# Six buffers of gathered rows in two stages of a graph network, and a reordered tail of the weighted stage

### What is the reference?

```python
# third layer: weighted sum of source rows
msgs = feat[src_idx] * affine[:, None]
agg = segment_sum(msgs, dst_idx, num_segments=feat.shape[0])
out = concatenate([feat, agg], axis=-1) @ mlp_w.T + mlp_b
# fourth layer: messages
node_feat = _mlp(x, W_node, b_node, g_node, beta_node)
edge_feat = _mlp(edge_attr, W_edge, b_edge, g_edge, beta_edge)
message = _mlp(concatenate([x[row], x[col], edge_feat], axis=1), W_msg, b_msg, g_msg, beta_msg)
out = segment_sum(message, col, num_segments=n) + node_feat
# around each layer
x = layernorm(x + layer(x))
```

### Which lines change?

Both gather stages get six buffers; the two new ones of each lie in spare memory and in `work[0]` (message stage) or `work[3]` (weighted stage). The stray row gets a tile of its own. In the weighted stage the sixth group waits for the transposes that read `work[3]`, and in the message stage for the masks that use `work[0]`. Two further semaphores are reused for the new buffers, so the counts waited for are worked out for each buffer. In the tail the third chunk's product is issued before the loop, and later ones one chunk earlier than before. The row of ones is written by ScalarE in seven pieces in groups 4 to 10 of the message stage instead of by GpSimd.

```diff
--- before.py
+++ after.py
@@ -182,6 +182,7 @@
         big, big2, big3 = second(GE), second(GE), second(GE)
         eaT = [second(2 * P, bf16)[0:KE, :].rearrange("p (h e) -> p h e", h=2) for i in range(2)]
         qwin = [second(3 * F, bf16) for i in range(2)]
+        rows += [r.rearrange("p (u f) -> p u f", f=F) for r in (second(U * F), work[0][:, 0:U * F])]
 
         third = Carve(0, 4 * ARENA)
         wadj = third(NB * PB).rearrange("p (b n) -> p b n", n=PB)
@@ -192,6 +193,8 @@
         woh = [third(U * P).rearrange("p (u n) -> p u n", n=P) for i in range(2)]
         er_out = third(GE)
         weaT = [third(2 * P, bf16)[0:KE, :].rearrange("p (h e) -> p h e", h=2) for i in range(2)]
+        wrows += [r.rearrange("p (u f) -> p u f", f=F) for r in (third(U * F), work[3][:, 0:U * F])]
+        stray_row = third(F)
         EPC = 8
         assert NG % EPC == 0
         fourth = [0]
@@ -1435,9 +1438,18 @@
                             turn(NCH + c - 1)
 
 
-        NROW = 4
+        NROW = 6
         summed, acc_done, added = sem("summed"), sem("acc_done"), sem("added")
-        gathered = [sem(f"gathered{i}") for i in range(NROW)]
+        gathered = [sem(f"gathered{i}") for i in range(4)] + got[0:2]
+        GOT = [0] * 4 + [(ROUNDS - 1) * NGATH // 3 * (16 * U)] * 2
+        assert (ROUNDS - 1) * NGATH % 3 == 0
+
+        def w_gathered(k):
+            r = k % NROW
+            return GOT[r] + (k // NROW + 1) * (16 * U)
+
+        W_GATHERED = [GOT[r] + -(-(NWG - r) // NROW) * (16 * U) for r in range(NROW)]
+        M_GATHERED = [-(-(NG - r) // NROW) * (16 * U) for r in range(NROW)]
         k_link = sem("k_link")
         eaT_ps, eaT_sb, er_ps = sem("eaT_ps"), sem("eaT_sb"), sem("er_ps")
         er_relu, er_stat, est_done = sem("er_relu"), sem("er_stat"), sem("est_done")
@@ -1518,20 +1530,18 @@
                     eng.wait_ge(l_idx, n + 1)
                     eng.sem_inc(loop_gate, 1)
                     eng.indirect_dma_start(
-                        out=wrows[NROW - 1][:, 0, :], out_offset=None, in_=table[:, :],
+                        out=stray_row, out_offset=None, in_=table[:, :],
                         in_offset=bass.IndirectOffsetOnAxis(ap=l_idx_sb[:, 0:1], axis=0)).then_inc(ws_rows, 16)
                 for k in range(NWG):
                     if k >= NROW:
                         eng.wait_ge(summed, k - NROW + 1)
                     elif k == NROW - 1:
-                        eng.wait_ge(l_sum, S * (ROUNDS + 1))
+                        eng.wait_ge(nd_bias, 2)
                     eng.sem_inc(loop_gate, 1)
                     for u in range(U):
                         eng.indirect_dma_start(
                             out=wrows[k % NROW][:, u, :], out_offset=None, in_=table[:, :],
                             in_offset=bass.IndirectOffsetOnAxis(ap=idx_all[:, WFIRST + k, u:u + 1], axis=0)).then_inc(gathered[k % NROW], 16)
-                eng.wait_ge(nd_read, NCH)
-                nc.gpsimd.memset(spare[F:F + 1, :], 1.0)
 
             @block.sync
             def _(eng):
@@ -1774,7 +1784,7 @@
                         eng.wait_ge(l_hot, n + 1)
                         eng.wait_ge(l_acc, n + 1)
                         eng.wait_ge(ws_rows, i * 16 + 16)
-                        nc.tensor.matmul(sum_ps, wrows[NROW - 1][:, 0, :], woh[1][:, 0, :], start=True, stop=True).then_inc(l_sum, 1)
+                        nc.tensor.matmul(sum_ps, stray_row, woh[1][:, 0, :], start=True, stop=True).then_inc(l_sum, 1)
                     eng.wait_ge(l_acc, S * (ROUNDS + 1) + 1)
 
                 def build_tile(t):
@@ -1814,7 +1824,7 @@
                     eng.wait_ge(gathot_up, HOT0 + k + 1)
                     if k:
                         eng.wait_ge(acc_done, k)
-                    eng.wait_ge(gathered[k % NROW], (k // NROW + 1) * (16 * U))
+                    eng.wait_ge(gathered[k % NROW], w_gathered(k))
                     for u in range(U):
                         last = nc.tensor.matmul(sum_ps[:, 0:WIN], wrows[k % NROW][:, u, :], woh[k % 2][:, u, 0:WIN], start=u == 0, stop=u == U - 1)
                     last.then_inc(summed, 1)
@@ -1868,14 +1878,14 @@
                         last = nc.tensor.matmul(ps67[:, j, 0:F], newT[c % 2][0:F, j * P:(j + 1) * P], mat("Wsrc"), start=True, stop=True)
                     last.then_inc(p_pmm, 1)
 
-                result_product(0)
-                result_product(1)
+                for c in range(3):
+                    result_product(c)
                 eng.wait_ge(er_relu, NG)
                 eng.wait_ge(eaT_sb, NG)
                 for c in range(NCH):
                     turn_result(c)
-                    if c + 2 < NCH:
-                        result_product(c + 2)
+                    if c + 3 < NCH:
+                        result_product(c + 3)
                     source_product(c)
 
 
@@ -1946,7 +1956,6 @@
 
 
         v_link = sem("v_link")
-        assert NWG % NROW == 0
         MSG0 = NG + 24
         names = "oh ohb eaT eaTs ohT ohTs er ers pre hs relu sq msq".split()
         q = {name: sem(f"q_{name}") for name in names}
@@ -1980,7 +1989,9 @@
                 K = passes(eng)
                 with eng.Fori(0, K) as k:
                     for g in range(NG):
-                        eng.wait_ge(q["hs"], k * NG + max(g - 1, 2))
+                        eng.wait_ge(q["hs"], k * NG + max(g - NROW + 3, 2))
+                        if g == NROW - 1:
+                            eng.wait_ge(q_pass, k + 1)
                         eng.sem_inc(loop_gate, 1)
                         for u in range(U):
                             eng.indirect_dma_start(
@@ -2066,6 +2077,9 @@
                         narrow_hots(g, g)
                         operands(g, g)
                         features(g, g)
+                    def ones_below(c):
+                        nc.scalar.activation(spare[F:F + 1, c * CW:(c + 1) * CW], one_col[F:F + 1, 0:1].to_broadcast([1, CW]), ACT.Copy)
+
                     def node_squares(c):
                         w = min(CW, N - c * CW)
                         eng.wait_ge(f_stat, k * NCH + c + 1)
@@ -2078,6 +2092,7 @@
                             operands(g + 2, g % 2)
                             features(g + 2, g % 2)
                         if NODE_SQ <= g < NODE_SQ + NCH:
+                            ones_below(g - NODE_SQ)
                             node_squares(g - NODE_SQ)
                         if g == NODE_BN:
                             batch_stddev(eng, 8, nb_var, nb_sd, k)
@@ -2148,7 +2163,7 @@
                     def add_rows(g):
                         wait("pre", g)
                         wait("relu", g - 1)
-                        eng.wait_ge(gathered[g % NROW], k * (NG // NROW * 16 * U) + NWG // NROW * (16 * U) + (g // NROW + 1) * (16 * U))
+                        eng.wait_ge(gathered[g % NROW], k * M_GATHERED[g % NROW] + (W_GATHERED[g % NROW] + (g // NROW + 1) * (16 * U)))
                         nc.vector.tensor_tensor(hsum.rearrange("p (u f) -> p u f", f=F), ps23[:, :, 0:F], rows[g % NROW][:, :, :], ALU.add).then_inc(q["hs"], 1)
 
                     def accumulate_sums(g, r):
```

### Where does the old version spend its time?

How to read it: one execution, slowest core, us unless ns; L and a number is a source line. 1 busy time by engine, 2 the same in 40 slices (tenths; PEclk the granted TensorE clock), 3 DMA queues, 4 the chain that set the end, 5 groups by cost and what they waited for, 6 DMA issues and landing times. The chain is left out here.

```text
span 3419.4 us, 66074 instructions
## 1 busy us (share of the span) xinstructions
PE 3077.7 (90%) x24666; PEld 2674.5 (78%) x24666; DVE 1752.9 (51%) x5404; ACT 1277.4 (37%) x2187; POOL 2230.3 (65%) x2212
## 2 busy tenths in 40 slices
PE   1699999999799989978999989878999999999996
PEld 0477777777688778867778777667999999999996
DVE  6999995243433424346775765445333333333334
ACT  4655553010200101014766655533443333333333
POOL 3466652776577576746777777626777777777772
PEclk9799999999899999978999999956887776767675
DMA  4355555777678767851212221212222222222221
GB/s 159 138 188 187 184 191 210 273 275 272 225 241 281 267 238 251 284 150 37 48 43 48 49 47 43 75 56 73 46 45 45 46 46 45 46 45 46 45 46 42
DMA packets 162468, 433.61 MB, mean 127 GB/s; under 512 B 62938, under 2 KB 105091, under 8 KB 141799
## 3 DMA queue, kind: packets, MB, share of 16 engines
q1 hardware_dynamic: 91528, 303.37, 24.2%
q0 software_dynamic: 70624, 126.01, 15.9%
HBM read 335.70 MB, written 93.49 MB: 126 GB/s over the span
## 5 line engine op out<-in xcount | busy, mean ns | idle before, releaser
L817 POOL DMA_INDIRECT work_all<-parts_dram,idx_all x768 | 817.7, 1065 | 351.0 <-issue 227.9
L1402 PE MATMUL ps<-arena 128*128 128x288 bf16 x7154 | 1026.3, 289 | 0.0
L1986 POOL DMA_INDIRECT arena<-table,idx_all x832 | 797.8, 959 | 292.7 <-issue 252.0
L1402 PEld LDWEIGHTS ps<-arena 128*128 128x128 bf16 x7154 | 712.6, 100 | 176.4
L1530 POOL DMA_INDIRECT arena<-table,idx_all x512 | 515.0, 1006 | 172.8 <-issue 153.6
L2268 PE MATMUL ps<-M,arena 96*128 96x96 f32 x1664 | 440.1, 364 | 31.6 <-DVE arena L2152 28.9
L2268 PEld LDWEIGHTS ps<-M,arena 96*128 96x128 f32 x1664 | 332.1, 248 | 33.4 <-issue 31.6
L1233 PE MATMUL ps<-arena,spare 128*128 128x245 bf16 x975 | 291.4, 305 | 31.0 <-ACT arena L870 18.6
L2146 DVE COPY arena<-ps 80x1024 bf16<-80x1024 bf16 x104 | 71.4, 687 | 480.0 <-PE ps L2254 480.0
L2270 PE MATMUL ps<-arena 80*128 80x96 bf16 x2496 | 302.4, 241 | 0.0
L870 ACT ACTIVATE arena<-ps 128x980 bf16<-128x980 f32 x234 | 231.3, 991 | 166.4 <-PE ps L1233 166.3
(11 more groups left out here) (398 smaller groups left out, 5154.6 us busy)
## 6 DMA issues: line engine op xcount, KB each, us to landing
arena<-blocks_dram SPq DMA_DIRECT2D x117, 1568.0 KB
blocks_dram<-arena SPq DMA_DIRECT2D x39, 1568.0 KB, 5.7
arena<-table,idx_all POOLq DMA_INDIRECT x1344
parts_dram<-arena SPq DMA_DIRECT2D x28, 504.0 KB, 3.2
work_all<-parts_dram,idx_all POOLq DMA_INDIRECT x768
ea_dram<-arena SPq DMA_DIRECT2D x1, 4992.0 KB, 13.3
TAB<-ea_dram SPq DMA_DIRECT2D x13, 384.0 KB, 3.3
arena<-ea_dram SPq DMA_DIRECT2D x1, 4992.0 KB, 15.1
```

Of the source, the lines that this page charges most:

```text
L817: eng.indirect_dma_start(out=gat_rows[kk % 3][:, u, :], out_offset=None, in_=parts_dram[:, :], in_offset=bass.IndirectOffsetOnAxis(ap=idx_ ...
L1402: last = nc.tensor.matmul(apply_ps[n % 2], blk[m % 3][:, b, :], Hs[:, b, :], start=b == 0, stop=b == NB - 1)
L1986: eng.indirect_dma_start(out=rows[g % NROW][:, u, :], out_offset=None, in_=table[:, :], in_offset=bass.IndirectOffsetOnAxis(ap=idx_all[:, ...
```

### How long did it take before?

| | |
|---|---|
| median of 3 runs | 3432.2 us (3421.37 to 3434.85) |
| profiled execution | 3421.17 us, span 3419.4 us |
| granted TensorE clock, whole span | 0.869 |
| busy over the span | PE 3077.7 us (90%), DVE 1752.9 (51%), ACT 1277.4 (37%), POOL 2230.3 (65%) |
| weighted gathers, first and last issue | 1516.4 and 2202.9 us |
| weighted stage, 1600 to 1700 us | PE busy 95.85 of 100 us, granted clock 1.00 |
| tail of the weighted stage | about 2213 to 2290 us |
| message gathers, first and last issue | 2290.6 and 3358.7 us |
| message stage, 2360 to 3370 us | granted clock 0.66 to 0.81, 0.73 weighted by length |
| message stage, 2950 to 3100 us | PE busy 149.51 of 150 us, granted clock 0.66 |
| L1489 on VectorE in the tail, in the chunks before | 0.17 us |

### What was expected?

The prediction took GpSimd's back-to-back gathers and a nearly always busy TensorE to share the limit in both gather stages. Weighted stage 16, tail 10 and message stage 10 made 36 us from 3432.2, so 3396 us, range 3376 to 3417.

### Faster or slower?

The edit saved 1.1% of the run time.

The changed kernel took 3385.41 us (median of 4 runs, 3378.06 to 3404.48), the kernel before 3427.55 us beside it (4 runs, 3421.37 to 3434.85). The ratio is 0.9885, 95% interval 0.9838 to 0.9932: about 39 us faster by the ratio, 42 us by the medians. The profiled execution took 3385.75 us, its span is 3384.0 us against 3419.4 us, and so 35.4 us are to be found in the two traces.

A forecast was written before the change was run, and what follows sets the result against it.

The forecast's parts named there:

- the tail: Tail: product issued one chunk ahead and GpSimd's fill of the ones row gone, together 10 us.
- the weighted stage: Weighted stage: GpSimd's 17.0 us stop for the stray-row loop goes, later gathers come earlier; 16 us.
- the order of the products: Tail: VectorE's 4.75 us wait per chunk goes, others then set the pace; about 1 us for each of six chunks, 6 us.
- the fill: Tail: without GpSimd's 5.32 us fill of the ones row, a VectorE operation slowed to 4.43 us recovers; 4 us.
- The message stage: Message stage: GpSimd's end moves by 18 us, part given back by TensorE's low granted clock; 10 us counted.
- The strongest way to the other side: Denser TensorE gets about 3% less clock, costing 30 us in the message stage, and queues crowd; about 3440 us; slower 0.03.
- The extra ScalarE work: Message stage: seven short copies fall where ScalarE has slack; in the 3440 us case they help crowd the queues.

### Why was the prediction right in its sum, and where its steps were off?

The forecast was 3396 us with a range of 3376 to 3417; the time was 3385 us, and 3392 us when it was measured again. That the sum came out is partly luck: in the two traces the tail gave 7.5 us more than its 10 and the weighted stage 7.7 us less than its 16. The main cause of the gain is that GpSimd stops no longer in two stages whose length its chain of gathers sets, and that the tail's products are issued a chunk ahead. With four buffers in both stages and the rest of the change kept the kernel took 3411.25 us, between 3431.03 us before and 3391.64 us with the whole change: about half of the gain, 19.6 us, is the buffers'. The other 19.8 us are nearly all the tail's, since the tile of its own for the stray row moved the chain of gathers by at most 1.1 us.

The weighted stage, where GpSimd stopped once for a loop over stray rows: "this stop goes, and all later gathers come 17 us earlier", worth 16 us. The mechanism holds: without what single gathers take above 0.945 us, the chain from first to last gather is 655 us with four buffers (654.1 to 655.5) and 638.5 us with six, in every profile. The two traces compared showed only 8.3 us, because the slow part of the gathers was 39.2 us in one and 31.3 in the other. That part was 29 to 52 us in seven profiles with the same code in this stage, and 30 to 47 us in three with four buffers, so it can't be called a price of the buffers. In the mean the stage took 702.6 us in the three with four buffers and 688.1 us in the seven with six, 14.5 us less. A tile of its own for the stray row, without more buffers, only moved the stop: GpSimd then waited 15.4 us for the first group's sums.

The tail: counted with 6 us for the order of the products and 4 us for the fill; the traces show 17.5 us. The term that was mis-sized is the order. I took "about 1 us for each of six chunks" because TensorE's other products would set the pace. With the order alone put back the tail took 69.8 in place of 58.0 us, so it is worth 11.9 us, 2 us a chunk. TensorE does set the pace, at 7.41 us for the later chunks, but in the first ones it had products in hand, and those took 4.7 us. The forecast also had no term for the clock. In the old order TensorE was busy 16.35 of 20 us and stayed at 0.50; in the new one it was busy all 20, and the clock then rose to 0.82. It rises sooner or later from profile to profile, and the tail is 49.7 to 58.0 us long in seven profiles with the new order, 53.5 in the mean, so the order is worth 11.9 us or more. The fill's price was right in the old order, 4.25 us (12.76 less 8.51 us from the last addition to the clearing of the sums); in the new one it was 2.7 us (12.77 less 10.09), each from one profile.

The message stage: 10 us forecast, 9.6 us in the two traces. The size was right by luck, since the reason was wrong. The forecast took TensorE, busy at a low granted clock, to share the limit with GpSimd's gathers. The step was "I count 10 us, since TensorE was granted least, 0.66, in the stretch where it was busiest, and I expect part to be given back so". Nothing that TensorE gave back can be seen: from the last gather's issue to the end it was 60.7 us before the change and 60.6 after it, and at most 61.5 us in every other kernel with all its gathers but one (64.5). With half of the gathers left out the part from the start of this stage to the end fell from 1119.4 to 931.0 us, at a granted clock of 0.86 to 0.97 in place of 0.71 to 0.74. So TensorE leaves 188 us of room, and its busy share of 98% (from 2600 to 3200 us) said nothing of it: it is busy because it runs at half its clock for long stretches, and it does so while gathers come every 10.0 us for work that takes 7.1 us at 0.97. What took the other 8 us lies in GpSimd's own chain: gathers that took longer, 20.1 us over the stage in the changed kernel and 11.5 us before. With seven of eight one-hot builds of VectorE left out this fell to 5.8 us and the stage got 14.0 us shorter, so most of it is gathers held up by VectorE.

The Trainium skill has a rule on this, in "SBUF — State Buffer", section "Who interferes with whom": `tensor_scalar` can enter a mode in which VectorE takes the port pair that it shares with GpSimd, and the later of the two blocks until the earlier is done. The trace agrees: in the tail the VectorE operation that began 0.92 us into GpSimd's fill took 4.43 us in place of 0.17 and ended with the fill. The gather beside eight such operations took 1.79 us in place of 0.94; the 0.85 us more are longer than any one of them (1.46 us for all eight), so it was held up by several in a row, which the rule as stated doesn't say.

On the clock the Trainium skill, in "TensorE: Matmul & The Clock Gate", section "HAM oscillation — how this bites in real kernels", describes a clock that goes up and down in a kernel whose TensorE waits for transfers. The trace agrees in the up and down: 0.50, 0.74, 0.94 and 0.63 in four neighbouring stretches of 20 us, with the idle time in the third. The waits are shorter here, at most 2.7 us, where the page's kernel waits about 3 to 5 us each time.

The strongest way to the other side, TensorE denser and granted 3% less clock, for 3440 us, didn't come: from 2600 to 3200 us TensorE was busy 586.6 in place of 581.3 us, and its clock was 0.71, beside 0.72 before. The extra ScalarE work had no cost that can be seen: with it taken away and the fill put back on GpSimd, the part from the start of the message stage to the end was 1116.7 us, and 1113.3 to 1121.9 us in the kernels that had it and six buffers there.

Open is why the message stage's gathers were held up somewhat more with six buffers (13.1 to 20.1 us in five profiles) than with four (11.5 to 16.7 in three). The ranges overlap, and it wasn't tried apart. In the two traces before and after the change nearly all of the difference lies in gathers beside a `tensor_scalar` operation: the others have 3.9 us of excess before and 4.7 us after. Closer timing of VectorE's builds and the gathers, now that neither waits, would explain it but is only argued.

### What carries over to other kernels?

Where an engine issues without a pause, the stage ends a fixed time behind its last issue, and every stop of that engine counts in full: look for its idle time with a cause, above all at the start of the stage, and give it just enough buffers to get past the first consumer. Don't take a busy TensorE at a low granted clock for the limit; leave out half of what feeds it and see whether the stage shrinks. Where a few microseconds are at stake and runs differ by ten, compare chains and stops inside the stages, and then let one pair on the same chip decide the total.

### What did the runs show of the hardware that was not expected?

- A gather issued by GpSimd takes 0.944 us (median) and the next starts 0.30 us later, whatever the buffer; beside dense VectorE one-hot builds in the weighted stage single ones took up to 5.5 us. Over 512 gathers this came to 29 to 52 us, from run to run, with the same code.
- TensorE was busy 98% of the time from 2600 to 3200 us and the stage still had 188 us of room. With half of the gathers left out, when rows were never late, its granted clock was 0.97 in place of 0.71 (2800 to 3000 us), with 1,823 and 2,494 matmuls in the same 200 us.
- A GpSimd fill of one row of 6,272 elements (5.32 us) stretched a VectorE operation on 7 columns from 0.17 to 4.43 us, the same in both kernels whose trace shows it, before the change and with the fill put back.
